# Where the zero rows are sent from, two token buffers, and an earlier bias fold

**Profiler page.** One profiled execution on the slowest core, in us unless ns is written; L12 is line 12 of the kernel. 1 busy time (PEld: TensorE's weight loads), 2 busy tenths in 40 slices (PEclk: granted clock), 3 DMA queues, 4 the chain that ended last, 5 costly groups with the idle time before them and its releaser, 6 DMA issues.

```text
span 2534.4 us, 64610 instructions
## 1 busy us (share of the span) xinstructions
PE 2146.2 (85%) x19438; PEld 1778.7 (70%) x19439; DVE 1756.9 (69%) x4852; ACT 1059.5 (42%) x2481; POOL 1509.9 (60%) x1835
## 2 busy tenths in 40 slices
PE   4539999999999999999999999999995999999950
PEld 3427777777777777777777777777774888899950
DVE  3446787778777777777787777778774444455558
ACT  0004444444444444444444444444442545555530
POOL 0233666666666666666666666666664656566640
PEclk9769999999999999999999999999997999999985
DMA  7891000000000000000000000000004565411136
GB/s 168 201 192 42 16 16 16 20 12 12 13 15 18 14 12 12 12 11 16 9 9 11 11 13 12 9 11 10 11 14 149 166 186 156 141 39 32 32 78 194
DMA packets 182305, 133.69 MB, mean 53 GB/s; under 512 B 42986, under 2 KB 161413, under 8 KB 182276
## 3 DMA queue, kind: packets, MB, share of 16 engines
q10 hardware_dynamic: 89760, 62.00, 10.3%
q1 hardware_dynamic: 55908, 59.26, 7.8%
q0 software_dynamic: 36608, 12.07, 2.6%
HBM read 79.67 MB, written 68.51 MB: 58 GB/s over the span
## 4 chain that ended last, share of the span: by engine, by line
PE 58%; DVE 18%; issue 8%; POOL 4%; ACT 3%; DMA 3%; SPq 2%; ACTq 2%; DVEq 1%; POOLq 0%
PE ps L573 14%; PE ps L787 7%; PE ps L582 6%; PE ps L635 6%; PE ps L794 6%; PE ps L650 4%; PE ps L616 3%; PE ps L594 3%; ACT big L835 3%; PE ps L643 2%; PE ps L585 2%; DMA big<-slots_x 2%; DVE rc L1310 2%; DVE sums L1301 2%; POOL rs L1011 2%
## 5 line engine op out<-in xcount | busy, mean ns | idle before, releaser
L573 PE MATMUL ps<-qm,wide 128*82 128x164 f32 x4096 | 668.3, 306 | 13.7 <-DVE qm L1344 10.5
L573 PEld LDWEIGHTS ps<-qm,wide 128*82 128x82 f32 x4096 | 551.2, 152 | 37.3 <-issue 22.5
L835 ACT ACTIVATE big<-ps 82x656 f32<-82x656 f32 x512 | 364.7, 712 | 412.6 <-PE ps L573 408.0
L1224 DVE TENSOR_REDUCE mx<-ps 82x4 f32<-82x656 f32 x512 | 411.8, 835 | 61.0 <-PE ps L616 49.2
L1046 POOL DMA_INDIRECT slots_x<-x,scu x256 | 366.8, 1433 | 101.5 <-issue 101.5
L1098 POOL DMA_INDIRECT choice_y<-big,eu x228 | 264.2, 1159 | 187.6 <-DVE big L1485 86.0
L941 ACT ACTIVATE big<-ps,b1c 128x128 f32<-128x128 f32 x912 | 261.1, 368 | 243.7 <-PE ps L787 160.8
L1065 POOL TENSOR_TENSOR qk<-wide 128x656 f32<-128x656 f32 x64 | 143.5, 2242 | 273.8 <-DVE wide L1322 273.8
L787 PE MATMUL ps<-big,wide 128*128 128x128 f32 x1824 | 255.6, 284 | 20.2 <-ACT big L941 17.1
L787 PEld LDWEIGHTS ps<-big,wide 128*128 128x128 f32 x1824 | 230.4, 194 | 30.9 <-ACT big L941 27.0
L794 PE MATMUL ps<-wide,big 128*128 x1824 | 250.7, 281 | 0.3
(11 more groups left out here) (178 smaller groups left out, 3432.8 us busy)
## 6 DMA issues: line engine op xcount, KB each, us to landing
wide<-in_w SPq DMA_DIRECT2D x128, 256.0 KB
slots_x<-zeros ACTq DMA_DIRECT2D x4, 5289.0 KB, 54.3
big<-slots_x ACTq DMA_DIRECT2D x228, 64.5 KB
choice_y<-zeros ACTq DMA_DIRECT2D x32, 328.0 KB
store<-in_x SPq DMA_DIRECT2D x64, 108.0 KB
big<-choice_y ACTq DMA_DIRECT2D x16, 320.0 KB
wide<-choice_y ACTq DMA_DIRECT2D x16, 320.0 KB
slots_x<-x,scu POOLq DMA_INDIRECT x256, 3.7
```

The costliest lines, as they stand in the source:

```text
L573: ins = pe.matmul(bank(p, j, HALF, g * N, (g + 1) * N), keys[p][:, j, g, s * HALF:(s + 1) * HALF], qm[p][:, g, :], start=True, stop=True)
L835: act.activation(pT[p][:, s, 4 * half:4 * half + 4, :].rearrange("p (b g) n -> p b (g n)", b=2), R[p][0:HALF, 2 * half:2 * half + 2, 0:2 * ...
L1224: dve.tensor_reduce(mx[p][:, s, :].rearrange("p (g j r) -> p j g r", g=2, j=4)[:, b:b + 2, :, HD], R[p][0:HALF, b:b + 2, 0:2 * N].rearrang ...
```

**Timings so far.**

| what | before |
|---|---|
| median of three runs | 2530.06 us (2529.89 to 2539.31) |
| profiled execution, and its span | 2536.24 us, 2534.4 us |
| busy share of the span | PE 85%, DVE 69%, POOL 60%, ACT 42% |
| DMA share in the first three of 40 slices | 0.7, 0.8, 0.9 |
| `slots_x<-zeros` in the DMA issues | 4 of 5289.0 KB, 54.3 us to landing; 1 of 3612.0 KB; 1 of 64.5 KB |
| longest wait of DVE L1153 in the first 280 us | 18.2 us |

**Task.**

```python
main = proj(x, W_main, b_main)
xl = proj(_shift2d(x, 0, -SHIFT), W_sx, b_sx)
xr = proj(_shift2d(x, 0, SHIFT), W_sx, b_sx)
yu = proj(_shift2d(x, -SHIFT, 0), W_sy, b_sy)
yd = proj(_shift2d(x, SHIFT, 0), W_sy, b_sy)
tok = jnp.concatenate([main, xl, xr, yu, yd], axis=-1)
h = (tok - mu) * jax.lax.rsqrt(var + EPS) * ln_g + ln_b
h = jnp.concatenate([h, txt], axis=1)
h = h + attention(layernorm(h))            # 8 heads, rotary positions
h = h + ffn(layernorm(h))
# ffn: x = z + attention(layernorm(z)); x2 = layernorm(x)
#      each row of x2 goes to its two best experts' buffers,
#      buf = zeros(E, C, H).at[expert, position].add(row), C = 656
#      y = gelu(buf @ w1 + b1) @ w2 + b2; out = x + gated rows of y
```

**Change tried.** The zeros come from a new 32-partition region (`no_rows`, 1763 numbers in each, 7052 B), in transfers that cover the slots of 32 experts each, twelve stretches for an expert. The first two quarters are issued by SyncE behind the last patches' loads and ahead of the first images' loads; the last two by ScalarE in the first pair; the slots past the 656 by ScalarE after the last tokens. The scatters wait for the part that they can reach. Tokens alternate between two buffers, and ScalarE issues their writes. The bias fold comes between the last patches and the last tokens on VectorE. Two semaphores of each normalization are merged into one.

```diff
+        no_rows = store[96:128, 0:CAP * ROW // 48]
...
-        tok = early(1600, [2 * IMG, 8, H])
+        tok = [early(1600, [2 * IMG, 8, H]),
+               store[0:2 * IMG, 3 * 4608:3 * 4608 + 8 * H].rearrange("p (a b) -> p a b", a=8)]
...
+        part = CAP // (B // GRP)
+        halves = slots_x[0:SLOTS, :].rearrange("(q z s) h -> z q s h", z=2, s=STRIDE)
+
+        def zero_rows(eng, z, r0, r1):
+            piece = (r1 - r0) * ROW // 12
+            rows = halves[z, :, r0:r1, :].rearrange("q s h -> q (s h)").rearrange("q (c w) -> q c w", w=piece)
+            return eng.dma_start(rows, no_rows[:, None, 0:piece].broadcast_to([32, 12, piece]))
+
+        def zero_part(eng, k, z):
+            return zero_rows(eng, z, k * part, (k + 1) * part)
...
+            def next_images(n):
                 for p in range(2):
                     sp.wait_ge(h_ready[p], c2(n, 0))
                     load_image(p, bass.ds(n * 2 + (2 + p), 1))
+
+            sp.wait_ge(no_rows_set, 1)
+            for k in range(2):
+                for z in range(2):
+                    zero_part(sp, k, z).then_inc(part_in[k], 16)
+            sp.wait_ge(tok_out[0], 16 + 16)
+            for p in range(2):
+                load_image(p, bass.ds(p, 1))
+            for i in range(2):
+                sp.wait_ge(tok_out[i], 16 * 2 + 16)
+            next_images(0)
+            for k in range(2):
+                sp.wait_ge(part_in[k], 32)
+                sp.sem_inc(parts_zeroed, 1)
+            next_images(1)
+            sp.wait_ge(slots_zeroed, 48 + 64)
+            sp.sem_inc(parts_zeroed, B)
+            with sp.Fori(2, B // 2 - 1) as n:
+                next_images(n)
...
-            with act.Fori(0, 2) as it:
-                for i in range(2):
-                    act.wait_ge(emb_ps, it * 2 + (i + 1) + 1)
-                    act.wait_ge(tokT_ps, it * 2 + i + 1)
-                    for j in range(NP):
-                        ins = act.activation(gpad[:, :, 1:7, 1 + j],
-                                             ps[:, 2 + j // 3, (j % 3) * ROWS:(j % 3 + 1) * ROWS].rearrange("p (b i) -> p b i", i=NP),
-                                             ACT.Identity)
-                    ins.then_inc(emb_sb, 1)
-
-                    part = CAP // (B // GRP)
-                    act.dma_start(slots_x[0:SLOTS, :].rearrange("(e s) h -> e s h", e=E)[
-                        :, bass.ds((it * 2 + i) * part, part), :].rearrange("e (s w) h -> e s (w h)", w=2),
-                        zeros[0:E, None, :].broadcast_to([E, part // 2, 2 * ROW])).then_inc(slots_zeroed, 16)
-                    act.wait_ge(tokT_ps, it * 2 + (i + 1) + 1)
-                    act.wait_ge(tok_ps, it * 2 + i + 1)
-                    act.activation(tokT[:, :, :], ps[:, 4:6, 0:288], ACT.Identity, bias=btok[:, 0:1]).then_inc(tokT_sb, 1)
-
+            def write_tokens(m, i):
+                act.wait_ge(tok_step, m * 8 + (4 * i + 4))
+                act.dma_start(tokens[bass.ds((m * 2 + i) * GRP, GRP), :, :].rearrange("(q b) n c -> (b n) q c", b=2),
+                              tok[i][:, :, :]).then_inc(tok_out[i], 16)
+
+            def embed(m, i):
+                act.wait_ge(emb_ps, m * 2 + (i + 1) + 1)
+                act.wait_ge(tokT_ps, m * 2 + i + 1)
+                for j in range(NP):
+                    ins = act.activation(gpad[:, :, 1:7, 1 + j],
+                                         ps[:, 2 + j // 3, (j % 3) * ROWS:(j % 3 + 1) * ROWS].rearrange("p (b i) -> p b i", i=NP),
+                                         ACT.Identity)
+                ins.then_inc(emb_sb, 1)
+                act.wait_ge(tokT_ps, m * 2 + (i + 1) + 1)
+                act.wait_ge(tok_ps, m * 2 + i + 1)
+                act.activation(tokT[:, :, :], ps[:, 4:6, 0:288], ACT.Identity, bias=btok[:, 0:1]).then_inc(tokT_sb, 1)
+
+            last = B // GRP // 2 - 1
+            embed(0, 0)
+            with act.Fori(0, last) as m:
+                embed(m, 1)
+                write_tokens(m, 0)
+                embed(m + 1, 0)
+                write_tokens(m, 1)
+            embed(last, 1)
+            write_tokens(last, 0)
+            write_tokens(last, 1)
+            act.wait_ge(no_rows_set, 1)
+            for z in range(2):
+                zero_rows(act, z, CAP, STRIDE).then_inc(slots_zeroed, 16)
             act.dma_start(slots_x[SLOTS:SLOTS + 128, :], zeros[:, 0:ROW]).then_inc(slots_zeroed, 16)
-            act.dma_start(slots_x[0:SLOTS, :].rearrange("(e s) h -> e s h", e=E)[:, CAP:STRIDE, :].rearrange(
-                "e (s w) h -> e s (w h)", w=2), zeros[0:E, None, :].broadcast_to([E, (STRIDE - CAP) // 2, 2 * ROW])
-                ).then_inc(slots_zeroed, 16)
...
+                    if first(lnum) and heavy:
+                        zero_part(act, 2 + lp, 0).then_inc(slots_zeroed, 16)
+                        zero_part(act, 2 + lp, 1).then_inc(slots_zeroed, 16)
...
+            pool.memset(no_rows, 0.0).then_inc(no_rows_set, 1)
+
+            def token_rows(it, i):
+                pool.wait_ge(tok_norm, it * 4 + (2 * i + 1))
                 settled(pool)
                 pool.tensor_scalar(tve[:, :], tmv[:, :, 1], EPS, None, ALU.add).then_inc(tok_step, 1)
-                pool.wait_ge(tok_step, it * 4 + 1)
+                pool.wait_ge(tok_step, it * 8 + (4 * i + 1))
                 pool.tensor_tensor(trs[:, :], tve[:, :], mhalf[0:2 * IMG, 0:8], ALU.pow).then_inc(tok_step, 1)
-                pool.wait_ge(tok_norm, it * 2 + 2)
+                pool.wait_ge(tok_norm, it * 4 + (2 * i + 2))
                 settled(pool)
                 g = lng[:, None, :].broadcast_to([2 * IMG, 8, H])
                 b = lnb[:, None, :].broadcast_to([2 * IMG, 8, H])
-                pool.tensor_tensor(tok2[:, :, :], tok[:, :, :], g, ALU.mult).then_inc(tok_step, 1)
-                pool.wait_ge(tok_step, it * 4 + 3)
-                pool.tensor_tensor(tok[:, :, :], tok2[:, :, :], b, ALU.add).then_inc(tok_step, 1)
-                pool.wait_ge(tok_step, it * 4 + 4)
-                settled(pool)
-                pool.dma_start(tokens[bass.ds(it * GRP, GRP), :, :].rearrange("(q b) n c -> (b n) q c", b=2),
-                               tok[:, :, :]).then_inc(tok_out, 16)
+                pool.tensor_tensor(tok2[:, :, :], tok[i][:, :, :], g, ALU.mult).then_inc(tok_step, 1)
+                pool.wait_ge(tok_step, it * 8 + (4 * i + 3))
+                pool.tensor_tensor(tok[i][:, :, :], tok2[:, :, :], b, ALU.add).then_inc(tok_step, 1)
+
+            with pool.Fori(0, B // GRP // 2) as it:
+                for i in range(2):
+                    token_rows(it, i)
...
-                pool.wait_ge(slots_zeroed, 16 * (B // GRP) + 32)
+                pool.wait_ge(parts_zeroed, n * 2 + (p + 1))
...
-                dve.wait_ge(tok_out, m * 32 + (16 * i + 16))
-                dve.tensor_copy(tok[:, :, :].rearrange("p (g q) c -> p g (q c)", g=2), ps[0:2 * IMG, 6:8, :]
+                dve.wait_ge(tok_out[i], m * 16 + 16)
+                dve.tensor_copy(tok[i][:, :, :].rearrange("p (g q) c -> p g (q c)", g=2), ps[0:2 * IMG, 6:8, :]
...
+            def fold_weights():
+                dve.wait_ge(consts_in, 16 * len(consts))
+                dve.tensor_copy(trib[:, :], trif[:, :]).then_inc(tables_step, 1)
+
+                dve.tensor_tensor(wqk0[:, :, :], wqk0[:, :, :], lastqk, ALU.subtract)
+                dve.tensor_tensor(wv0[:, :], wv0[:, :], lastv, ALU.subtract).then_inc(tables_step, 1)
+                dve.wait_ge(tables_step, 2)
+                dve.tensor_tensor(wqk0[H - 32:H, :, :], wqk0[H - 32:H, :, :], biasqk, ALU.add)
+                dve.tensor_tensor(wv0[H - 32:H, :], wv0[H - 32:H, :], biasv, ALU.add).then_inc(tables_step, 1)
+
             def first_patches(m, i):
                 patches(m, i)
+                if isinstance(m, int) and m == 1 and i == 1:
+                    fold_weights()
```

More of the change, by code:

```diff
@@ L232, in program @@
         tok_norm = sem("tok_norm")
-        tok_out = sem("tok_out")
+        tok_out = [sem(f"tok_out{i}") for i in range(2)]
+        no_rows_set = sem("no_rows_set")
+        part_in = [sem(f"part_in{i}") for i in range(2)]
+        parts_zeroed = sem("parts_zeroed")
         waits_passed = sem("waits_passed")
@@ L242, in program @@
         stat_step = [sems(f"stat_step_{l}") for l in ln]
-        ve_ready = [sems(f"ve_ready_{l}") for l in ln]
-        rs_ready = [sems(f"rs_ready_{l}") for l in ln]
+        rs_step = [sems(f"rs_step_{l}") for l in ln]
         xh_ready = sems("xh_ready")
@@ L805, in _ @@
                 act.sem_inc(s, 1)
+            for s in tok_out:
+                act.sem_inc(s, 16)
             act.wait_ge(memset_done, 1)
             act.wait_ge(patch_consts_in, 16 * len(patch_consts))
-            with act.Fori(0, 2) as it:
-                for i in range(2):
-                    act.wait_ge(emb_ps, it * 2 + (i + 1) + 1)
-                    act.wait_ge(tokT_ps, it * 2 + i + 1)
-                    for j in range(NP):
```

(46 more changed lines are left out.)

**Outcome.** The kernel now needs 0.66% more time.

The changed kernel takes 2548.20 us (median of 15 runs, 2541.91 to 2553.68) against 2530.06 (2525.78 to 2540.7): ratio 1.0066, 95% interval 1.0053 to 1.0079. It is slower by about 17 us, where 39 us less had been forecast. The profiled execution took 2551.88 us.

A forecast was written before the change was run, and what follows sets the result against it. Transfers, not an engine's arithmetic, were taken to bound the kernel where the change acts. Gains of 8 us, 14, 10 and 7, together 39, would start attention at about 140 us; predicted time 2491 us, range 2478 to 2508.

The forecast's parts named there:

- the 14.4 MB of zeros: After the first images' loads: these zeros need 75 us more, to about 215, before the second pair's scatter at about 250.
- Attention would start at about 140 us: Start of attention: gains of 39 us together bring it to about 140 us, from first products at 179.12.
- the third patch group: Early patch loads: with the zeros out of the way, this group lands and is gathered about 8 us sooner.
- ScalarE's stall: ScalarE on the tokens' path, held issuing a zero transfer for 15.84 us: removing this gives 14 us.
- the token buffer: VectorE's 18.16 us wait for the one buffer to be written out: a second buffer gives another 10 us.
- the bias fold: Before attention: moving it off the chain gives 7 us; its longest instruction takes 3.25 us.
- The zeros' rate: SyncE's queue from about 66 us: zeros, patches and tokens move at 192 GB/s, so first images land at about 136.
- the strongest way to the other side: Zeros from 32 partitions move at 96 GB/s, first images land near 190 us, scatters wait: 2548 us; slower overall given 0.03.
- The steady pairs don't change: Steady stage, after the first pairs: the change leaves the time of each pair of images as it was.

**Why the prediction was wrong.**

**The main cause.** The prediction took the 14.4 MB of zeros that were left after the first images' loads as harmless, because they would be done before a scatter needs them. They were done in time: they had gone out by 240 us, and the first scatter starts at 271.42. But the 10.8 MB that ScalarE issues in the first pair, in rows of 7052 bytes, stand beside SyncE's load of image 3, in rows of 512 bytes, and the prediction put that load at nothing. This is the step that failed. The load took 46.4 us (191.37 to 237.79), VectorE idled 33.96 us for it, and TensorE worked 0.97 us between 210 and 240 us. The lead of 29.14 us at image 1 became a lag of 5.67 us at image 3. With the image's text loads cut into pieces of 32, 14, 80 and 2 rows and nothing else changed, the idling fell to 7.75 us and the kernel took 2527.84 us (ratio to before 0.9993 against 1.0066, about 18 us). The same cut in the kernel before, where nobody waits for a load among the zeros, brought 3 us, with an interval that holds 0. With the loads uncut and the zeros in rows of 2064 bytes, the load took 20.7 us, while the DMA engines stayed 93% busy with zeros up to 240 us. So it is the length of the other queue's rows that the small load pays for, and not the bytes that stand in that queue.

How often it pays can be estimated from these numbers. At 205 GB/s over 16 engines, 4988 bytes more in a row are 0.39 us; the load took 25.7 us longer; that is about 66 long rows, one after another, beside a load of 164 small ones. The Trainium skill, "DMA: Bandwidth & Descriptors", section "Queues, rings and completion order", says that each DMA engine goes round the queues it has work for and drains a whole packet from one before it takes the next. By that rule a small transfer pays at each of its turns for what the other queue moves in between; the trace agrees in direction, with 46.4 and 20.7 us.

How many engines a load of 46 or 82 rows runs on is not in any row here. The Trainium skill, "DMA: Bandwidth & Descriptors", section "Why a DMA increments its semaphore by 16 and not by 1", says that it is the largest number up to 16 that divides the slowest dimension of both sides, which in these loads is the row count. By that rule of the Trainium skill an estimate is 2 engines for 46 rows and for 82, and 16 for 32 and for 80; the fall from 46.4 to 20.2 us with the cut fits it, and no run here shows the engines themselves.

**Attention would start at about 140 us.** It started at 150.59: of the 39 us that the prediction added up, 28.5 came. Its terms were 8 us for the third patch group, 14 for ScalarE's stall, 10 for the token buffer and 7 for the bias fold.

- The third group was gathered 15.6 us sooner (66.72 us against 82.35), twice what was expected.
- 6.8 us of that were lost again. The second buffer doesn't help the third group, which takes the first one again, and that buffer's write was issued at 87.56 us and took 35.7 us beside SyncE's zeros, so that VectorE waited 12.21 us for it. The prediction gave this write no time at all. With the zero rows at 2064 bytes it landed within 17 us of its issue (87.82 to 104.65 at the latest), but even then attention started no sooner (151.25 us): another token write, SyncE's issues and the last group's own chain took its place. The write was also issued late: GpSimd had finished these tokens at 76.62 us, and in ScalarE's program the issue stands behind the next group's embedding, 10.9 us later. What an earlier issue would bring was not tested.
- ScalarE's stall and the wait for the one buffer are gone between the third and the fourth group, and gave 18.3 us in place of 24. The prediction counted them one after the other. The wait of 18.16 us ended at 158.48 in the kernel before, so it began at 140.32, 6.4 us before the stall ended at 146.69.
- The bias fold gave 1.5 us in place of 7. It ran at 108 to 111 us, as said, and its long instruction took 1.22 us in place of 3.25. But in the kernel before it ran beside GpSimd's own work on the last tokens, which was done at 173.53 us when the fold was done at 173.68. GpSimd's work stayed in the chain, and ScalarE's issues of the last slots' zeros (145.87 to 150.13 us) came into it.

This miss alone would not have taken the time out of the range: with the 28.5 us kept to the end an estimate is 2530 - 28.5 + 2.7 (the semaphores, below), about 2504 us.

**The zeros' rate.** 192 GB/s was expected on SyncE's queue, and the strongest way to the other side was a rate of half that from 32 partitions. From 80 to 115 us the DMA engines moved 203 to 214 GB/s, mostly these zeros, and 204 to 206 from 210 to 235 us with ScalarE's. That rival is false, though its time of 2548 us is the one measured: the right number came from a cause that was not at work.

**The steady pairs don't change.** They do, slightly. Merging two semaphores into one, which the prediction passed over, makes each pair 0.08 to 0.09 us longer: four pairs take 214.36 us against 214.02, 214.35 with the merge put alone into the kernel before, and 214.02 with it taken out of the changed one. That is 2.7 us of the 17. Why a shared count costs that is open.

**What stays open.** The first pair and the drift account for 5.7 and 2.7 us, 8.4 of about 17. The two traces themselves differ by 14.8 us in their spans, and there the rest has a place, though not a cause. Some pairs, in which the granted clock is 0.94 to 0.97 in place of 1.00, take 1.3 to 2.1 us longer; the changed kernel's trace has two more of them than the one before, 3.5 us in all. The last stage takes 633.5 us (from 1915.74) in the changed kernel and 630.1 in the one before, 3.4 us more. But the last stage took 625.9, 627.2 and 630.1 us in the three kernels with the old zeros and 627.9, 629.6, 631.7, 633.5 and 633.7 in the five with the new ones, so the two sets overlap. The kernel with the cut loads and the semaphores apart is the one of 633.7: it was 12.6 us ahead from the third pair to the eleventh, but is only 0.22% (5.6 us) faster in the runs. Single traces settle neither.

**What to carry to other kernels.**

A bulk transfer that nobody waits for isn't free for a small one that somebody does: before moving it, list the small loads that will be asked for while it drains, and the slack of each (here image 3 had about 12 us, and needed 46). The bulk transfer's row length matters, and not only its bytes. Here rows of 7052 bytes let ScalarE go on after at most 2.98 us and held the small load for 46.4 us; rows of 2064 bytes held it for 20.7 us and ScalarE for 13.00 and 13.74. The better cure was to cut the small load (2527.84 us against 2538.08). And a saving at the start is kept only if the steady loop finds all of its inputs there: follow the lead from image to image before it is counted.

**What the runs showed of the hardware.**

- A load of 82 KB from another queue took 46.4 us beside zeros in 7052-byte rows, 20.7 us beside the same zeros in 2064-byte rows, and 3.4 us from the first issue to use with none beside it.
- An issue on SyncE's queue is slower under that load too: 2.10 and 2.18 us for image 3's text loads, 0.26 and 0.30 for image 2's; with four pieces 9.93 against 1.52 us.
- Zeros from a source of only 32 partitions went out with the DMA engines moving 204 to 206 GB/s, 98 to 99% busy, in rows of 7052 bytes (210 to 235 us), and 199 GB/s, 93% busy, in rows of 2064 bytes (210 to 240 us). Before, from 64 partitions in rows of 1032 bytes, it was 192 GB/s and 93%. No loss from the narrower source shows.
- The same VectorE addition on 32 partitions (1024 numbers each) took 3.25 us beside a GpSimd multiplication and 1.22 us at a place where GpSimd was idle. GpSimd's multiplication took 3.46 us there, and 2.34 us with no fold beside it.
